# A written-out order for three attention levels, filler products on TensorE, and one row of maxima sent by GpSimd

### What does this kernel compute?

```python
def _mha(x, Win, bin_, Wout, bout):                  # 8 heads of 32
    q, k, v = jnp.split(x @ Win.T + bin_, 3, axis=-1)
    scores = jnp.einsum('bqhd,bkhd->bhqk', q, k) * scale
    attn = jax.nn.softmax(scores, axis=-1)
    out = jnp.einsum('bhqk,bkhd->bqhd', attn, v).reshape(B, T, D)
    return out @ Wout.T + bout
def _forward(x, params):                             # 3 levels, windows of 128, 256, 512
    for level in range(NUM_LEVELS):
        stride = chunk - OVERLAP
        outs = [_mha(cur[:, i:min(i + chunk, L)], *params[level]) for i in range(0, L, stride)]
        cur = jnp.concatenate(outs, axis=1)[:, :L]
        chunk *= 2
x = x + _forward(_layernorm(x), params)
x = x + _L0_ffn_ref(_layernorm(x))                   # shared expert, and 2 of 8 routed experts
```

### What does the change do?

The plan is no longer built by nested loops but read from a table of words: `ST` is the next burst, `=` the sums and products that are owed, `K`, `Q`, `S`, `M`, `V` as above, `C`, `A`, `B` the preparation of weights, `H` a hook, and `W4` four products of the identity with itself, of 256 columns each, whose result is not read. `R` is a new step. In it POOL issues one DMA for the one row of maxima, rounded to the matmul's type; the low row, its VectorE instruction and its DMA are gone, and `ST` contracts over 97 rows in place of 98.

```diff
+ORDER = """
+T0 W2 T1 K0 Q0 S0.0 K1 S0.1 S0.2 S0.3 Q1 M0 R0 S1.0 S1.1 S1.2 S1.3 A1 M1 V00.0 V00.2 R1 C1.0 B1 C1.1 K2
+ST Q2 ST ST C1.2 C1.3 ST
+ST S2.0 S2.1 S2.2 S2.3 K3 Q3 ST W4 M2 ST R2 S3.0 S3.1 S3.2 S3.3 ST =
+ST ST ST V01.2 M3 W1 ST W1 A2 = R3 V01.0
+ST ST ST K4 = ST Q4 = S4.0 S4.1 S4.2 W4 K5 S4.3 V10.0 S4.4 S4.5 S4.6 S4.7 C2.0 M4 Q5 W3 V10.2 R4 W3 C2.1
+C2.2 ST S5.0 S5.1 S5.2 ST S5.3 C2.3 ST K6 S5.4 Q6
+ST B2 S5.5 S5.6 S5.7 ST M5 = ST R5 W3 ST =
...
+ST ST S10.5 = S10.6 S10.7 ST S10.8 ST K11 S10.9 PX S10.10 = S10.11
+ST ST S10.12 ST S10.13 Q11 S10.14 ST
+S10.15 W1 ST = M10 ST R10 V21.0 ST
+ST ST = S11.0 S11.1 S11.2 ST V21.2 S11.3 ST S11.4 S11.5 =
...
-    cell(0, K[2], Q[2], prep[1][2:3], prep[1][3:])
-    cell(1, S[2], K[3], Q[3], MT[2])
-    cell(2, S[3], V[0, 1][:1], V[0, 1][1:], MT[3])
...
-        nm = sb("nm", [16, 3, 2, P])
+        nm = sb("nm", [16, 3, P])
...
-                if kind == "MT":
-                    h = number(*op[1:])
-                    sy.wait_ge(a_dve, a_dve_no[op])
-                    for r in range(2):
-                        sy.dma_start(stacked[96 + r:97 + r, slot(h), 1, :, :].bitcast(F32),
-                                     nm[:, slot(h), r, :]).then_inc(rows_in[slot(h)], 16)
...
             def attn_op(op):
+                if op[0] == "ROW":
+                    h = number(*op[1:])
+                    pool.wait_ge(a_dve, a_dve_no[("MT", *op[1:])])
+                    gp.dma_start(stacked[96:97, slot(h), 1, :, :].bitcast(F32),
+                                 nm[:, slot(h), :]).then_inc(rows_in[slot(h)], 16)
...
-                    wait(dve, rows_in[slot(h)], 32 * earlier(h))
-                    ve.tensor_scalar(nm[:, slot(h), 0, :].bitcast(F32R), bk[0:16, 0:P], -1.0, None, ALU.mult)\
-                        .then_inc(nmh_done, 1)
-                    dve.wait_ge(nmh_done, h + 1)
-                    ve.scalar_tensor_tensor(nm[:, slot(h), 1, :].bitcast(F32R), bk[0:16, 0:P], -1.0, nm[:, slot(h), 0, :],
-                                            ALU.mult, ALU.subtract).then_inc(a_dve, 1)
+                    wait(dve, rows_in[slot(h)], 16 * earlier(h))
+                    ve.tensor_scalar(nm[:, slot(h), :].bitcast(F32R), bk[0:16, 0:P], -1.0, None, ALU.mult)\
+                        .then_inc(a_dve, 1)
...
-                        last = te.matmul(st[:, c:c + qv], stacked[0:98, slot(h), 0, g, c0 + kt * P:c0 + (kt + 1) * P],
-                                         stacked[0:98, slot(h), 1, g, c0:c0 + qv], start=True, stop=True)
+                        last = te.matmul(st[:, c:c + qv], stacked[0:97, slot(h), 0, g, c0 + kt * P:c0 + (kt + 1) * P],
+                                         stacked[0:97, slot(h), 1, g, c0:c0 + qv], start=True, stop=True)
...
+                if kind == "WARM":
+
+                    k = sum(o[0] == "ST" for o in attn[:attn.index(op)])
+                    wait(pe, exp_done, k - 1)
+                    dst = st[:, k % 2 * BANK:k % 2 * BANK + BANK // 2] if k else o_bank[:, 0:BANK // 2]
+                    for _ in range(op[2]):
+                        te.matmul(dst, ident[:, :], spread_tile(ident[:, :], BANK // 2 // P), start=True, stop=True)
```

More of the change, by code:

```diff
@@ L103, in values_of @@
     return [("V", l, u, v) for v in range(0, len(levels[l].steps(u)), 2)]
-def attention_plan(levels, out_tiles):
[L110 to L141, removed]
-    cell(0, K[2], Q[2], prep[1][2:3], prep[1][3:])
-    cell(1, S[2], K[3], Q[3], MT[2])
-    cell(2, S[3], V[0, 1][:1], V[0, 1][1:], MT[3])
[L145 to L172, removed]
@@ new lines @@
+ORDER = """
[4 more added lines that the diff above has]
+ST ST ST K4 = ST Q4 = S4.0 S4.1 S4.2 W4 K5 S4.3 V10.0 S4.4 S4.5 S4.6 S4.7 C2.0 M4 Q5 W3 V10.2 R4 W3 C2.1
+ST C2.2 ST S5.0 S5.1 S5.2 ST S5.3 C2.3 ST K6 S5.4 Q6
+ST B2 S5.5 S5.6 S5.7 ST M5 = ST R5 W3 ST =
+ST ST S6.0 V11.2 ST S6.1 K7 Q7 ST S6.2 S6.3
@@ new lines @@
+ST = ST S6.4 S6.5 ST S6.6 S6.7 M6 R6 ST =
+ST V11.0 S7.0 ST S7.1 ST S7.2 ST S7.3 = S7.4 S7.5
+ST S7.6 K8 ST S7.7 ST Q8 M7 ST R7 =
+ST K9 ST S8.0 S8.1 S8.2 S8.3 ST Q9 ST V20.0 S8.4 =
+ST S8.5 S8.6 S8.7 ST V20.2 ST ST S8.8 S8.9 S8.10 S8.11 = S8.12 S8.13 S8.14 S8.15 PR M8 P1 R8
+ST S9.0 S9.1 S9.2 ST S9.3 S9.4 ST ST S9.5 S9.6 S9.7 S9.8
+ST ST K10 ST S9.9 ST S9.10 =
+ST S9.11 S9.12 ST = S9.13 Q10 ST S9.14 S9.15 ST = M9
+ST R9 ST ST ST
+ST = ST S10.0 S10.1 ST S10.2 PO ST S10.3 S10.4
+ST ST S10.5 = S10.6 S10.7 ST S10.8 ST K11 S10.9 PX S10.10 = S10.11
@@ new lines @@
+ST ST S10.12 ST S10.13 Q11 S10.14 ST
+ST S10.15 W1 ST = M10 ST R10 V21.0 ST
+ST ST = S11.0 S11.1 S11.2 ST V21.2 S11.3 ST S11.4 S11.5 =
+ST S11.6 ST S11.7 O0 ST S11.8 ST H S11.9 S11.10 O2
+ST ST = S11.11 ST H S11.12 ST S11.13 H S11.14 S11.15
+ST ST H = M11 R11 H ST ST H =
+ST ST ST W6 H ST = H
+ST ST H ST W1 ST H
+ST ST H ST ST H =
+ST = H ST H ST ST =
+"""
+def attention_plan(levels, out_tiles):
+    bursts = [(l, u, hg, b) for l in range(len(levels)) for u in range(2) for hg in range(2)
+              for b in range(len(levels[l].bursts(u)))]
+    group = lambda h: (h // 4, h // 2 % 2, h % 2)
+    fills = {"PR": ("PR",), "P1": ("PW1",), "PO": ("PWO",), "PX": ("PX",)}
+    plan, owed, heads, warm = [], [], 0, 0
+    for word in ORDER.split():
+        kind, at = word[0], word[1:].split(".")
+        if word == "ST":
+            l, u, hg, n = bursts[heads // 4]
+            plan.append(("ST", l, u, hg, n, heads % 4))
+            heads += 1
+            if heads % 4 == 0:
+                ends = n == len(levels[l].bursts(u)) - 1
+                owed.append([("PS", l, u, hg, n)] + ([("INV", l, u, hg)] if ends else []) + [("PV", l, u, hg, n)]
+                            + ([("NORM", l, u, hg)] if ends else []))
+        elif word == "=":
+            plan += owed.pop(0)
+        elif word in fills:
+            plan.append(("FILL", fills[word]))
+        elif word == "H":
+            plan.append(("HOOK", 1.0))
+        elif kind == "T":
+            plan.append(("T1", int(at[0])))
+        elif kind in "KQ":
+            plan.append((kind, *group(int(at[0]))))
+        elif kind == "S":
+            plan.append(maxima_of(levels, *group(int(at[0])))[int(at[1])])
+        elif kind in "MR":
+            plan.append(({"M": "MT", "R": "ROW"}[kind], *group(int(at[0]))))
+        elif kind == "V":
+            plan.append(("V", int(at[0][0]), int(at[0][1]), int(at[1])))
+        elif kind == "C":
+            plan.append(("FILL", ("PC", int(at[0]), int(at[1]) // 2, int(at[1]) % 2)))
+        elif kind in "AB":
+            plan.append(("FILL", ({"A": "PT", "B": "PB"}[kind], int(at[0]))))
+        elif kind == "O":
+            plan.append(("OP", int(at[0])))
+        elif kind == "W":
+            plan.append(("WARM", warm, int(at[0])))
+            warm += 1
+        else:
+            raise ValueError(word)
+    assert heads == 4 * len(bursts) and not owed
@@ L176, in attention_plan @@
     return plan
-FIRST_OUT, ROOMS = 21, (1.0, 1.0)
 FROM_PACK = (0, 1, 2, 3, 4, 5, 8)
@@ L461, in block_kernel @@
         stack_in = [sem("stack_in0"), sem("stack_in1"), sem("stack_in2")]
-        nmh_done, rows_in, ones_in = sem("nmh_done"), [sem("rows_in0"), sem("rows_in1"), sem("rows_in2")], sem("ones_in")
+        rows_in, ones_in = [sem("rows_in0"), sem("rows_in1"), sem("rows_in2")], sem("ones_in")
         st_ready, exp_done, ps_done, pv_done = sem("st_ready"), sem("exp_done"), sem("ps_done"), sem("pv_done")
@@ L626, in _ @@
             for s in range(3):
-                gp.memset(stacked[96:98, s, 0, :, :].bitcast(F32), 1.0).then_inc(ones_in, 1)
+                gp.memset(stacked[96:97, s, 0, :, :].bitcast(F32), 1.0).then_inc(ones_in, 1)
             pool.wait_ge(ones_in, 3)
@@ L1095, in attn_op @@
                         pe.wait_ge(stack_in[slot(h)], STACK * (earlier(h) + 1))
-                        pe.wait_ge(rows_in[slot(h)], 32 * (earlier(h) + 1))
+                        pe.wait_ge(rows_in[slot(h)], 16 * (earlier(h) + 1))
                         pe.wait_ge(ones_in, 1 + slot(h))
```

### Where does the old version spend its time?

How to read it: one execution, slowest core, us unless ns; L and a number is a source line. 1 busy time by engine, 2 the same in 40 slices (tenths; PEclk the granted TensorE clock), 3 DMA queues, 4 the chain that set the end, 5 groups by cost and what they waited for, 6 DMA issues and landing times.

```text
span 399.1 us, 5481 instructions; the slowest of 8 cores (392.3 to 399.1 us)
## 1 busy us (share of the span) xinstructions
PE 308.5 (77%) x2024; PEld 220.7 (55%) x2024; DVE 199.3 (50%) x459; ACT 123.8 (31%) x236; POOL 52.4 (13%) x66
## 2 busy tenths in 40 slices
PE   7479843868967569636849959769779989999897
PEld 2377633757535456515626425336336658878685
DVE  2481351355325082423696628554664464948370
ACT  1322420211124233213405424332434702616060
POOL 2600010100000010100110003801050041130300
PEclk9787995886688687897877989998995999999999
DMA  6749484033653351060700436700000000000000
GB/s 161 234 107 203 100 180 95 3 78 81 140 140 85 76 127 34 0 141 20 158 4 0 90 71 225 152 11 1 3 1 2 0 2 26 2 27 2 0 27 28
DMA packets 22222, 28.31 MB, mean 71 GB/s; under 512 B 4349, under 2 KB 12211, under 8 KB 22195
## 3 DMA queue, kind: packets, MB, share of 16 engines
q1 hardware_dynamic: 22195, 27.94, 29.7%
HBM read 7.78 MB, written 1.05 MB: 22 GB/s over the span
## 4 chain that ended last, share of the span: by engine, by line
PE 53%; issue 23%; DVE 11%; POOL 4%; DMA 3%; SPq 3%; ACT 2%; POOLq 0%; DVEq 0%
PE gen L1023 18%; PE st L1113 7%; PE sum L1133 5%; DVE mx L827 5%; PE o L1133 4%; PE st L1240 3%; PE gen L1176 3%; PE gen L1083 3%; POOL cw L670 2%; DMA bouts_sb<-bout 2%; SPq L550 2%; PE st L1023 2%; PE gen L1170 2%; ACT pack L705 1%; PE gen L1240 1%
## 5 line engine op out<-in xcount | busy, mean ns | idle before, releaser
L727 ACT ACTIVATE probs<-st 128x512 f32<-128x512 f32 (+2 forms) x112 | 61.1, 575 | 120.1 <-PE st L1113 119.4
L827 DVE TENSOR_REDUCE mx<-gen 128x1 f32<-128x512 f32 (+3 forms) x110 | 68.7, 672 | 45.5 <-PE gen L1083 28.4
L1113 PE MATMUL st<-stacked 98*128 98x512 f32 (+3 forms) x184 | 54.8, 375 | 41.8 <-issue 38.1
L1113 PEld LDWEIGHTS st<-stacked 98*128 98x128 f32 x184 | 34.0, 218 | 66.5 <-issue 60.3
L647 POOL TENSOR_TENSOR xt_lo<-o_n,xt_hi 128x512 fp32r<-128x512 f32 (+2 forms) x12 | 14.1, 1178 | 228.2 <-DVE xt_hi L864 228.2
L819 DVE SCALAR_TENSOR_TENSOR pack<-gen,bcol,pack 128x512 fp32r<-128x512 f32 x16 | 12.0, 750 | 45.0 <-ACT pack L705 45.0
L1133 PE MATMUL sum<-probs,ones 128*32 128x512 f32 (+4 forms) x368 | 31.4, 452 | 0.8 <-DVE o_n L849 0.8
L1133 PE MATMUL o<-probs,v_sb 128*32 128x512 f32 (+4 forms) x368 | 29.7, 433 | 0.5 <-issue 0.5
L1023 PE MATMUL gen<-xt_hi,wl_hi 128*128 128x448 f32 (+3 forms) x46 | 20.7, 450 | 11.1 <-DVE xt_lo L809 4.7
L1083 PE MATMUL gen<-stacked 96*128 96x512 f32 (+1 forms) x80 | 27.1, 386 | 1.7 <-DVE mx L827 1.7
L1240 PE MATMUL st<-late 128*128 128x256 f32 x108 | 25.4, 385 | 1.1 <-ACT probs L727 1.1
(11 more groups left out here) (186 smaller groups left out, 551.7 us busy)
## 6 DMA issues: line engine op xcount, KB each, us to landing
stacked<-pack SPq DMA_DIRECT2D x144, 128.0 KB, 2.4
late<-winT SPq DMA_DIRECT2D x3, 768.0 KB, 8.0
late<-rw SPq DMA_DIRECT2D x2, 512.0 KB, 4.6
late<-x SPq DMA_DIRECT2D x1, 1024.0 KB, 5.4
late<-rw SPq DMA_DIRECT2D x1, 1024.0 KB, 7.6
out<-late SPq DMA_DIRECT2D x4, 256.0 KB, 2.1
late<-woutT SPq DMA_DIRECT2D x3, 256.0 KB, 7.0
probs<-x SPq DMA_DIRECT2D x1, 512.0 KB, 5.5
```

The lines of the kernel that those rows point to most:

```text
L727: ac.activation(queries(probs[:, (k - 1) % 2, g * BANK:(g + 1) * BANK]), queries(st[:, g % 2 * BANK:(g % 2 + 1) * BANK]), ACT.Exp, scale=S ...
L827: ve.tensor_reduce(mx[:, slot(number(l, u, hg)), t0:t0 + n], bk[:, 0:n * lev.width].rearrange("p (t k) -> p t k", k=lev.width), AX_X, ALU. ...
L1113: last = te.matmul(st[:, c:c + qv], stacked[0:98, slot(h), 0, g, c0 + kt * P:c0 + (kt + 1) * P], stacked[0:98, slot(h), 1, g, c0:c0 + qv], ...
```

### How long did it take before?

| | |
|---|---|
| time, median of 3 runs | 400.62 us (399.41 to 409.23) |
| profiled execution: its time | 400.99 us |
| profiled execution: span of the slowest core | 399.1 us |
| PE busy | 308.5 us (77%) |
| DVE busy | 199.3 us (50%) |
| ACT busy | 123.8 us (31%) |
| POOL busy | 52.4 us (13%) |
| "issue" on the chain that ended last | 23% |
| POOL's two longest instructions, L654 and L658 | 4.61 and 6.07 us, from 246.85 to 257.6 us |
| idle of POOL before L654, until the DMA of `x` | 2.26 us |

### What happened to the run time?

The kernel takes 368.61 us (median of 4 runs, 366.79 to 370.53) in place of 401.51 us (median of 4 runs). An execution can fall into a slower state (409.23 us, one of the four before), so all ratios here compare fast runs alone, while medians and ranges hold every run.

The account below looks back on a forecast made before the run. Up to some 290 us TensorE was taken to lack operands of the score bursts, held up by SyncE's queue. Sum: 400.6 - 20 - 3 + 6 = 383.6, say 384 us, 80% range 373 to 397 us.

Parts of the forecast that it names:

- TensorE's unnamed waits: Score bursts waited eight times for something unnamed, 38.1 us in all, 12.0 us at the longest; read as SyncE's queue.
- 20 us for half of the waits: At the score bursts, about half of 41.3 us of waits would go; the copies' own issues and landing stay.
- the clock apart as 3 us: Over the whole slow part, identity products filling remaining waits would lift the low granted clock, saving perhaps 3 us.
- One row in place of two: Twelve VectorE instructions of 0.28 us and twelve issues would go, about 3 us, mostly hidden.
- 6 us for POOL's issue and new waits: A POOL issue and new waits behind POOL's own work may cost 6 us.
- the case for a slower kernel: Block 10's row behind POOL's two long instructions, copies still binding, products delaying ready work: about 408 us; over 2% slower: 0.07.

### Why was the prediction right about the queue and wrong in its size?

**The main cause.** Each of the 12 blocks of scores needs 12 copies of its keys and queries ("stacking copies"), and the row or rows of its negated maxima. In the kernel before, SyncE issued both in one queue, and the rows of maxima stood behind the copies of a later block: in 8 of the 12 blocks they left 1.5 to 12.3 us after VectorE had them ready (once behind loads of weights too), in the other four within 0.1 us. The prediction read TensorE's unnamed waits ("issue") as this queue and had GpSimd send the row at once; that step held. Three pairs of kernels differ in nothing but the engine that issues this one DMA: in the order of the kernel before (the old order), without identity products, the kernel took 397.60 us with the row on SyncE and 368.65 us with it on POOL (28.95 us); in the new order, with the products, 397.66 and 368.61 us (29.0 us); in the new order, without them, 398.97 and 364.63 us (34.3 us, the one pair timed in one session). It is not that SyncE stood still for the maxima: with POOL sending the row and SyncE still waiting for the maxima, the old order took 370.21 us.

The DMA timeline of SyncE in the kernel before shows block 2, counted from 0 (start, length, queue, line, transfer, count):

```profile
45.15 1.14 SPq L557 DMA_DIRECT2D stacked<-nm  x2
46.33 17.09 SPq L550 DMA_DIRECT2D stacked<-pack  x24
63.47 11.45 SPq L557 DMA_DIRECT2D stacked<-nm  x4
```

24 copies of blocks 2 and 3 take 17.1 us to issue, and the rows of block 2 leave at 63.47 us. VectorE had finished them at 53.42 us, as its timeline in the same kernel shows (the second line ends at 53.14 + 0.28):

```profile
52.84 0.27 DVE L834 TENSOR_SCALAR nm<-gen 16x128 fp32r<-16x128 f32 x1
53.14 0.28 DVE L837 SCALAR_TENSOR_TENSOR nm<-gen,nm 16x128 fp32r<-16x128 f32 x1
```

TensorE's first burst of block 2 then started at 66.07 us, after 12.02 us of "issue". With the row on POOL in the old order VectorE finished the row at 51.88 us and POOL sent it at once:

```profile
52.17 0.49 POOL L679 DMA_DIRECT2D stacked<-nm  x1 [17.36 <-DVE nm L873]
```

and the burst waited 2.73 us, now for the copies themselves (TensorE's timeline in that kernel):

```profile
55.55 0.52 PE L1149 MATMUL st<-stacked 97*128 97x128 f32 x3 [2.73 <-DMA stacked<-pack]
```

The Trainium skill says under "Issuing engines are not separate DMA queues" (DMA: Bandwidth & Descriptors) that issuing from several engines only saves sequencer time, "which is usually small relative to the DMA itself". Here it was not small: 12 issues in a row took 7.7 us, one copy 2.4 us from issue to landing.

**20 us for half of the waits.** The prediction took half of the 41.3 us that the bursts waited as gone, since the copies' own issue and landing stay. "Half" was a guess that no row supports, and as idle time it was close, which is partly luck: with the queue alone moved, in the old order with one row, the bursts' waits for "issue", for the row and for the copies fell by 18.2 us (31.8 to 13.6) on the slowest cores. Between the kernel before and the one after they fell by 25.3 us (41.3 to 16.0).

**The step that failed: pricing a wait by its length alone, with the clock apart as 3 us and given to the identity products.** I counted the waits as lost time, 20 us, took 6 us off for POOL, and priced the clock as a small effect of the products. But the waits also lower the clock, so taking them away paid twice: 28.95 us where the forecast had 14 for the queue. In the old order, as a mean over the eight cores, PE's busy time for the same 2024 matmuls was 311.1 us with the row on SyncE (mean span 391.6 us, granted clock 0.866) and 300.6 us with the row on POOL (362.6 us, 0.903). Of 29.0 us of span 10.5 us are matmuls that ran faster and 18.5 us are idle time. One can watch it in TensorE's timeline of the kernel before, after its wait of 6.93 us in level 1, the second of the three attention levels (each line is one product of 512 columns, or two of 256):

```profile
181.70 0.77 PE L1113 MATMUL st<-stacked 98*128 98x256 f32 x2 [6.93 <-issue]
182.27 0.63 PE L1023 MATMUL gen<-xt_hi,wl_hi 128*128 128x512 f32 x1
182.70 0.63 PE L1023 MATMUL gen<-xt_lo,wl_hi 128*128 128x512 f32 x1
183.12 0.63 PE L1023 MATMUL gen<-xt_hi,wl_lo 128*128 128x512 f32 x1
...
187.50 0.39 PE L1023 MATMUL gen<-xt_lo,wl_hi 128*128 128x512 f32 x1
187.73 0.40 PE L1023 MATMUL gen<-xt_hi,wl_lo 128*128 128x512 f32 x1
```

Behind the idle time starts are 0.42 us apart, 512 columns at 1.2 GHz; five microseconds on they are 0.23 us apart, the level of 2.4 GHz. The granted clock of the same kernel was 1.00 from 168.2 to 170.0 us, before the wait, 0.50 from 181.7 to 184.4 us, right behind it, and 1.00 again from 187.2 to 190.0 us.

"TensorE: Matmul & The Clock Gate" of the Trainium skill ties this to the loop ("Loop structure matters more than you think": a loop that waits for a DMA in each pass lets the clock drop); this trace agrees, and over level 1 as a whole the granted clock was 0.79 with the row on SyncE and 0.88 with it on POOL (old order).

**The products** were to lift the clock and gain. They cost: without them the changed kernel took 364.63 us, 4.0 us less. The waits they were to fill had mostly gone with the queue, and PE spent 11.3 us more (312.2 against 300.9 us, mean of eight cores), of which 5.4 us show in the span. With the row on SyncE, where the waits stay, they raised the mean granted clock more, from 0.857 to 0.886, and the kernel with them read 1.3 us lower (397.66 against 398.97 us), which is within the intervals.

**The table's order** had no term of its own. With the row on POOL and without products it was worth 4.0 us (364.63 against 368.65 us in the old order), with the row on SyncE nothing (398.97 against 397.60 us).

**One row in place of two** was put at about 3 us, mostly hidden; the sum holds 3 us only once, and I read that one as the clock's. With one row on SyncE in the old order the kernel took 397.60 us, ratio 0.995 (0.992 to 0.997): 2.2 us.

**6 us for POOL's issue and new waits.** The 28.95 us already contain what POOL's sending cost, and it was little. The issue took 0.52 us against 0.59 us on SyncE, and the row landed after 2.1 us against 1.9 us. But block 10's row did stand behind POOL's two long instructions, as the case for a slower kernel had said. POOL's timeline after the change, in which VectorE had the row ready at 221.50 us:

```profile
217.53 4.57 POOL L665 TENSOR_TENSOR late<-late,brow 128x2048 f32<-128x2048 f32 x1 [12.72 <-DMA late<-x]
222.20 6.06 POOL L669 TENSOR_SCALAR late<-late 128x2304 f32<-128x2304 f32 x1
228.21 0.59 POOL L652 DMA_DIRECT2D stacked<-nm  x1
```

The row left 6.7 us late, and the chain that ended last has it (start, length, what):

```profile
223.07 7.01 issue
230.08 1.19 PE st L1122 x2
```

The same burst waited 2.92 us in the kernel before, but 6.54 us in the new order with the row on SyncE, so little of its 7.01 us is POOL's price. Block 3's row too left 7.0 us after VectorE had it, at 68.95 us, because POOL first took its share of an earlier step of the plan and waited 4.81 us for VectorE there; the burst waited 3.60 us. So a head of the queue remains, on another engine, and for two blocks.

**The sum, measured.** From 400.0 us before, one change behind the other: 2.2 us off for the single row, 28.95 off for the queue, 4.0 off for the order, 4.0 on for the products: 368.9 us, against 368.6 measured. That these add up shows little, as each is the step from one kernel to the next; in another sequence the order and the products come out otherwise, as above. The forecast had 14 us for the queue with POOL's cost taken off, 3 for the clock and nothing for the order, and its range ended at 373 us, since it held the queue at about 20 us. That the products (4.0 us on in place of 3 off) and the order (4.0 off in place of nothing) nearly cancel is luck; it leaves the queue as nearly the whole of the 15 us between 383.6 and 368.6.

### What carries over to other kernels?

Put a short DMA that ends a dependency on a queue in which nothing long stands ahead of it; look first at when its data were ready and when its issue started. In this kernel a wait of TensorE cost its length and then the matmuls behind it that ran at the lower clock: 10.5 us on top of 18.5 us. Filler products are to be measured again after the waits that they fill have gone.

### What was not expected of the hardware?

That the queue of the engine which issues, and not the transfer, was the limit: 24 copies took 17.1 us to issue while each landed 2.4 us (median) after its issue. That sending the row from POOL cost about as much as from SyncE: 0.52 us against 0.59 us for an issue, 2.1 against 1.9 us to landing. And that 58 more matmuls in the trace (29 identity products, each recorded as two matmuls) raised the mean granted clock from 0.898 to 0.907 and still made the kernel 4.0 us slower.
